# One-step normalisation, and the low halves of the attention weights moved from GpSimd to VectorE

## The chip, the cores and the metric

The kernel runs on one core of a Trainium2 chip. TensorE multiplies, VectorE, ScalarE and GpSimd do the work on rows and tiles, SyncE issues loads and stores; each engine has a queue of its own, run in order, and semaphores tie the queues together. The metric is the device time of one execution in microseconds, median of three runs. The profile is one execution of the same program.

## What is computed

3125 nodes with 256 features, 50000 directed edges sorted by target. The input is normalised; a graph network (sum over neighbours, two matrices, batch norms) and four layers of linear attention with feed-forward run on it; both are added to x, and eight experts with top-2 routing follow.

```python
def _layernorm(x, axis=-1, eps=1e-05):
    m = jnp.mean(x, axis=axis, keepdims=True)
    v = jnp.var(x, axis=axis, keepdims=True)
    return (x - m) / jnp.sqrt(v + eps)
...
        for i in range(DEPTH):
            h = _layernorm(x, ln1_g[i], ln1_b[i])
            x = x + _linear_attn(h, Wq[i], Wk[i], Wv[i], Wo[i], bo[i])
            h = _layernorm(x, ln2_g[i], ln2_b[i])
            x = x + (jax.nn.gelu(h @ W1[i] + b1[i], approximate=False) @ W2[i] + b2[i])
...
xn = _layernorm(x, axis=-1)
x = x + _L0_gnn_ref(xn, ...) + _L0_mix_ref(xn[None], ...)[0]
x = x + _L0_ffn_ref(_layernorm(x, axis=-1)[None], ...)[0]
```

## The kernel before

**Tiles.** The 3125 rows are 25 tiles of 125 (TT), in 5 groups of 5 (NG, TG). X, the running rows, stays on the chip. Products of single precision are made of three half-precision products: every operand is split into a high half and a low half (value times 64 minus its high half). ScalarE makes the high halves, in most places VectorE the low ones.

**Layers.** A loop over the four layers (L458 on GpSimd, L696 on TensorE, L1598 on VectorE) has two phases. Phase A goes over the groups for keys, queries, values and the context. Phase B goes over the groups in `step` (L674 and L1538): step g runs ff1 of group g in eight chunks m (two of 128 columns' products at a time lie in FFP), the attention output of group g+1, and ff2 of group g in five tiles j. In between lies the normalisation of the next things: U2 is the norm ahead of the feed-forward (of group g+1, in this step), U1 the norm ahead of the next layer's attention (of group g, done in the next step). Step 0 has no U1 norm to do, and the last step no group to come.

**One normalisation.** VectorE takes bn_stats per tile (L1520) and bn_aggr (L1525, "the moments"), then GpSimd's `rstd` (L365) makes v+eps (VE, L368), its power -1/2 (RS, L370) and mean\*r (MR, L372), all on 125x5 numbers; VectorE's `norm` (L1252) computes x\*r - mean\*r per tile; TensorE transposes (`turn`, L550), ScalarE scales and makes the high half (`ln_hi`), VectorE the low half (`ln_lo`, L1262). In a step VectorE does the norm of U1 between `gelu_lo(0)` and `gelu_lo(1)` (L1549), and TensorE needs gelu_lo(m-2) before chunk m.

**Edges.** The neighbour sum is spread over the 20 steps, six units each. For a unit SyncE loads a list of 512 edges (IDXR, `edges_of`, L284), GpSimd issues four indirect gathers of rows (`gathers`, L444), VectorE makes a one-hot (`one_hot`), and TensorE multiplies (`aggregate`, L636), one unit behind each of the chunks 1 to 6 of ff1. A list for the next step may be loaded when the unit in its slot has been aggregated in this step; SyncE waits for that ahead of each load.

**Weights of attention.** Wq, Wk, Wv, Wo of the next layer come in five pieces of 410 columns into one buffer STA, one per step. SyncE's queue in a step is `next_wa` (L311), then `edges_of` for the six lists of the next step. `next_wa` waits until the piece before has been split (wa_used). ScalarE makes the high half behind `ln_hi` of the step (`split_hi_a`), then GpSimd makes the low half in `split_a` (L416): STA times 64, minus the high half.

**GpSimd's queue in a step**: gathers of units 0 to 3 of the next step, `rstd(U2)`, gathers of units 4 and 5, `rstd(U1)`, `split_a`. TensorE waits at the top of a layer (L698) until all five pieces are split.

Of the kernel before, what the change touches and what calls it, by code (L numbers as in the profile page):

```python
# [19 lines left out]
F32 = mybir.dt.float32  # L20
# [33 lines left out]
W_UP = 64.0  # L54
# [9 lines left out]
WAS, WBS = WA // NG, WB // NG  # L64
# [5 lines left out]
def build(nc, a):  # L70
    ctx = ExitStack()
    with ctx:
        def sb(name, shape, dt):
            return ctx.enter_context(nc.sbuf_tensor(name, shape, dt))
# [123 lines left out]
        class Unit:  # L198
            def __init__(self, k):
                self.ST = sb(f"ST{k}", [TT, TG, 6], F32)  # L200
                self.MV = sb(f"MV{k}", [TT, TG, 2], F32)
                self.VE = sb(f"VE{k}", [TT, TG], F32)
                self.RS = sb(f"RS{k}", [TT, TG], F32)
                self.MR = sb(f"MR{k}", [TT, TG], F32)
                self.stats = sem(f"ln{k}_stats")
                self.moments = sem(f"ln{k}_moments")
                self.scales = sem(f"ln{k}_scales")
                self.h = sem(f"ln{k}_h")
                self.turned = sem(f"ln{k}_turned")
                self.hi = sem(f"ln{k}_hi")  # L210
                self.lo = sem(f"ln{k}_lo")

        UX, U1, U2, U3 = Unit("x"), Unit("1"), Unit("2"), Unit("3")

        names = """edge_consts dst_float list_step bn_step x_loaded xn_hl_hi xn_hl_lo xn_stored z_init ctx_scl fac ctx_turned k_sum consts consts0 prm0_loaded prm_loaded wa_loaded wa_used wa_split wb_loaded wb_used wb_split k_mm k_max v_hi q_max qv_mm qv_evac q_exp q_sum q_rinv q_norm q_turned q_hi q_lo ke ke_turned kt_hi kt_lo ctx_zero ctx_mm ctx_acc ctx_lo bo_loaded bo_up m_mm m_sum m_hi m_lo ao_mm ao_evac f1_mm g_hi g_lo f2_mm f2_evac eps_ready out_stored held dst_loaded cnt cnt_mm g_list list_ready consts1 bias_step oh_loc oh_done agg_mm agg_add gw_loaded zs z_turned zt t_mm t_evac t_stat bn_mv bn_b xhl_loaded xhl_used th_relu th_hi th_lo y_mm y_evac y_stat r_relu r_turned x1 x_in_loaded x_in_used x_plus mw_loaded mw_used mw_split rw_lo x_tok log_mm log rt comb cbg cb_turned ct cb_mm cb_add e1_mm eg_hi eg_lo e2_mm e_out""".split()
        S = {n: sem(n) for n in names}

        idx_loaded = [sem(f"idx_loaded{u}") for u in range(RING)]
# [140 lines left out]
        def _(pool):  # L359
# [5 lines left out]
            def rstd(U, u):  # L365

                hold(pool, U.moments, (u + 1) * TG)
                pool.tensor_scalar(U.VE[:, :], U.MV[:, :, 1], 1.0, EPS, ALU.mult, ALU.add).then_inc(U.scales, 1)  # L368
                pool.wait_ge(U.scales, 3 * u + 1)
                pool.tensor_tensor(U.RS[:, :], U.VE[:, :], EXPO[:TT, 0:TG], ALU.pow).then_inc(U.scales, 1)  # L370
                pool.wait_ge(U.scales, 3 * u + 2)
                pool.tensor_tensor(U.MR[:, :], U.MV[:, :, 0], U.RS[:, :], ALU.mult).then_inc(U.scales, 1)  # L372


            pool.memset(EXPO[:, :], -0.5).then_inc(S["consts0"], 1)
# [40 lines left out]
            def split_a(i, g):  # L416


                hold(pool, S["wa_split"], 3 * i + 1)
                pool.tensor_scalar(STA[:, :], STA[:, :], W_UP, 0.0, ALU.mult, ALU.add).then_inc(S["wa_split"], 1)  # L420
                pool.wait_ge(S["wa_split"], 3 * i + 2)
                pool.tensor_tensor(WAs[:, 1, ds(g * WAS, WAS)], STA[:, :], WAs[:, 0, ds(g * WAS, WAS)],
                                   ALU.subtract).then_inc(S["wa_split"], 1)
                hold(pool, S["wa_split"], 3 * i + 3)
                pool.sem_inc(S["wa_used"], 1)

            def split_b(i, g):

# [29 lines left out]
            with pool.Fori(0, L) as l:  # L458
# [22 lines left out]
                with pool.Fori(0, NG - 1) as g:  # L481
                    n = l * NG + g
                    gathers(n + 1, range(0, 4))
                    rstd(U2, n + 1)
                    gathers(n + 1, range(4, RING))
                    rstd(U1, n + NG)
                    split_a(n + NG, g)
                split_a(l * NG + 2 * NG - 1, NG - 1)
                gathers(l * NG + NG, range(EXTRA))
                rstd(U1, l * NG + 2 * NG - 1)  # L490

# [45 lines left out]
        def _(pe):  # L537
# [157 lines left out]

            with pe.Fori(0, L) as l:  # L696

                pe.wait_ge(S["wa_split"], 3 * (l * NG + NG))  # L698
                pe.wait_ge(S["f2_evac"], l * NG * TG + 1)
                def turn_k(n, m):  # L700

# [130 lines left out]
                aggregate(L * NG, u, (S["f2_evac"], L * NG * TG + 1))  # L832
            pe.wait_ge(S["gw_loaded"], 80)
            by_twos(pe, gnn1)
            pe.wait_ge(S["wa_split"], 3 * (L + 1) * NG)
            by_twos(pe, gnn2)

            def turn_r(g, u):
# [392 lines left out]
        def _(v):  # L1231
# [306 lines left out]
            def step(g, n, before, after, first=False):  # L1538
# [231 lines left out]
            n = 6  # L1770
# [157 lines left out]
```

## Time and profile before

| | us |
|---|---|
| median of three runs | 1856.6 (1850.58 to 1860.45) |
| the profiled execution | 1856.39 |
| its span, first to last instruction | 1854.6 |
| TensorE busy | 1535.4 (83%) |
| VectorE busy | 1227.2 (66%) |
| ScalarE busy | 972.2 (52%) |
| GpSimd busy | 753.4 (41%) |

In the page and the rows PE is TensorE, DVE VectorE, ACT ScalarE, POOL GpSimd, SPq SyncE's queue. An operation is told by its tile names as out<-in. A time in a timeline counts from the start of the span. What stands in brackets is the idle time of that engine ahead of the instruction and what ended it; "issue" is idle time that no wait of the profile explains. No engine is busy throughout, so the question at each place is which wait ends last there.

### The profile page before, as it was taken

What the parts mean: (1) busy time and instruction counts of PE and PEld (TensorE: products, weight loads), DVE (VectorE), ACT (ScalarE), POOL (GpSimd) and SP (SyncE); (2) the same over time, 40 slices, a digit from 0 to 9 for tenths busy, and PEclk for the clock granted to TensorE, in tenths of its full rate; (3) what the DMA queues carried; (4) which work ended last, traced back from release to release, by engine and by line L of the source; (5) the groups of instructions that cost most, each with busy time, mean ns of one, the idle gap of its engine ahead of it and who ended that gap; (6) DMA issues with size and microseconds to landing.
All of it is one profiled execution on the core that took longest, in us unless ns stands there. A gap on an engine that the chain in (4) does not pass through costs nothing.

```text
span 1854.6 us, 41308 instructions
## 1 busy us (share of the span) xinstructions
PE 1535.4 (83%) x11587; PEld 1249.1 (67%) x11587; DVE 1227.2 (66%) x3626; ACT 972.2 (52%) x2287; POOL 753.4 (41%) x900
## 2 busy tenths in 40 slices
PE   0278699988789998969998887998887778999998
PEld 0156588876568786648887665887764566777776
DVE  4789677758867775967776796766544575554554
ACT  2765455646456564545566454555546634444443
POOL 3243666632466652356664336665421140000000
PEclk9999899999889999979999997999998858998999
DMA  2121232220133221022331112387531210000000
GB/s 97 47 67 32 76 86 81 81 54 19 44 82 86 74 77 38 28 59 75 84 85 52 46 32 67 84 74 73 53 67 63 71 55 1 14 8 6 14 14 15
DMA packets 66227, 101.14 MB, mean 55 GB/s; under 512 B 27684, under 2 KB 47162, under 8 KB 66106
## 3 DMA queue, kind: packets, MB, share of 16 engines
q0 software_dynamic: 23424, 63.99, 16.0%
q1 hardware_dynamic: 42682, 35.69, 6.7%
q8 instruction: 57, 0.93, 0.2%
q14 instruction: 64, 0.52, 0.1%
HBM read 93.24 MB, written 6.40 MB: 54 GB/s over the span
## 4 chain that ended last, share of the span: by engine, by line
PE 45%; POOL 13%; DVE 13%; issue 11%; DMA 8%; ACT 7%; DVEq 1%; SPq 1%; POOLq 0%; ACTq 0%
PE TM L567 19%; PE FFP L567 18%; POOL KV L451 8%; PE TM L643 3%; DMA QS<-in_x 2%; POOL RS L370 2%; PE PT L717 2%; ACT PT L967 2%; DMA X<-in_x 2%; ACT FT L965 2%; DMA QN<-xn_hl 1%; ACT HID L1029 1%; DVE QS L1255 1%; DVE H L1255 1%; DVE ST L1520 1%
## 5 line engine op out<-in xcount | busy, mean ns | idle before, releaser
L451 POOL DMA_INDIRECT KV<-xn_hl,IDXR x488 | 468.6, 960 | 252.0 <-issue 164.0
L567 PE MATMUL FFP<-FT,WBs 128*128 (+2 forms) x1920 | 288.0, 302 | 25.4 <-DVE HID L1535 14.7
L567 PE MATMUL TM<-WBs,HID 128*125 128x256 f16 x2400 | 278.5, 274 | 20.1 <-DVE X L1515 20.1
L567 PEld LDWEIGHTS TM<-WBs,HID 128*125 128x125 f16 x2400 | 264.6, 137 | 26.6 <-issue 13.7
L567 PEld LDWEIGHTS FFP<-FT,WBs 128*128 128x128 f16 x1920 | 188.6, 99 | 104.8 <-DVE HID L1535 18.8
L1078 ACT ACTIVATE HID<-FFP,PRM 128x375 f16<-128x375 f32 x320 | 168.2, 526 | 145.1 <-PE FFP L567 145.1
L965 ACT ACTIVATE FT<-PT,PRM 128x250 f32 (+3 forms) x240 | 132.4, 552 | 213.0 <-PE PT L559 213.0
L1535 DVE TENSOR_TENSOR HID<-FFP,HID 128x375 f16<-128x375 f32 x320 | 145.7, 478 | 56.8 <-ACT FFP L1080 55.7
L1208 ACT ACTIVATE HID<-FFP,EB 128x375 f16<-128x375 f32 (+1 forms) x160 | 83.7, 523 | 152.0 <-PE FFP L567 152.0
L567 PE MATMUL TM<-KV,HID 128*125 128x256 f16 (+1 forms) x1200 | 154.7, 277 | 6.0 <-DVE X L1843 3.9
L1080 ACT ACTIVATE FFP<-FFP,PRM 128x375 f32<-128x375 f32 x320 | 159.5, 498 | 0.0
L567 PE MATMUL TM<-WAs,FT 128*125 128x512 f16 x600 | 147.7, 389 | 12.7 <-DVE QS L1466 12.2
L567 PE MATMUL FFP<-FT,KV 128*128 (+2 forms) x960 | 146.6, 304 | 0.3 <-issue 0.3
L567 PEld LDWEIGHTS TM<-KV,HID 128*125 128x125 f16 x1200 | 133.3, 138 | 19.7 <-DVE X L1821 11.7
L466 POOL TENSOR_TENSOR QN<-QS,RINV 125x256 f32<-125x256 f32 x100 | 59.0, 615 | 211.6 <-DVE RINV L1478 211.6
L1515 DVE SCALAR_TENSOR_TENSOR X<-TM,X 125x256 f32 (+1 forms) x200 | 83.1, 417 | 79.8 <-PE TM L589 63.0
L1821 DVE SCALAR_TENSOR_TENSOR X<-TM,Z,X 125x256 f32 (+1 forms) x200 | 92.6, 477 | 60.8 <-PE TM L567 60.6
L643 PE MATMUL TM<-KV,OH 128*125 128x256 f16 x976 | 128.1, 275 | 4.1 <-DMA KV<-xn_hl,IDXR 2.9
L967 ACT ACTIVATE PT<-PT,PRM 128x250 f32<-128x250 f32 (+1 forms) x240 | 126.5, 527 | 0.0
L1262 DVE TENSOR_TENSOR FT<-PT,FT 128x500 f32 (+1 forms) x132 | 77.5, 587 | 69.8 <-ACT PT L967 69.3
L567 PEld LDWEIGHTS FFP<-FT,KV 128*128 128x128 f16 (+1 forms) x960 | 94.5, 100 | 41.3 <-issue 7.8
L559 PE MATMUL PT<-IDF,H 125*128 125x125 f32 x290 | 52.2, 322 | 81.3 <-DVE FT L1262 42.2
(227 smaller groups left out, 2720.2 us busy)
## 6 DMA issues: line engine op xcount, KB each, us to landing
STB<-in_wb SPq DMA_DIRECT2D x20, 410.0 KB, 3.4
KV<-xn_hl,IDXR POOLq DMA_INDIRECT x488
STA<-in_wa SPq DMA_DIRECT2D x25, 205.0 KB, 3.0
WBs<-in_mw SPq DMA_DIRECT2D x5, 819.5 KB, 4.3
X<-in_x SPq DMA_DIRECT2D x5, 625.0 KB
xn_hl<-KV SPq DMA_DIRECT2D x5, 625.0 KB
QS<-in_x SPq DMA_DIRECT2D x5, 625.0 KB
out<-X SPq DMA_DIRECT2D x5, 625.0 KB
```

The lines of the kernel that those rows point to most:

```text
L451: pool.indirect_dma_start(out=GAT[:, r, c, :], out_offset=None, in_=a["xn_hl"], in_offset=bass.IndirectOffsetOnAxis(ap=IDXR[:, r, 2 * c:2 ...
L567: last = pe.matmul(out, lhs(x, k), rhs(y, k), start=(k == 0 and s == 0), stop=(not more and k == chunks - 1 and s == len(PASSES) - 1))
L643: last = pe.matmul(TM[:TT, u % 2, :D], OH[:, u, c, :], GAT[:, u, c, s * D:(s + 1) * D], start=(c == 0 and s == 0), stop=(c == EC - 1 and s ...
L965: act.activation(ft(0, c, g * GT + off, w), ps, ACT.Identity, bias=bias[:, c:c + 1], scale=scale[:, c:c + 1]).then_inc(U.hi, 1)
L967: act.activation(ps, ps, ACT.Identity, bias=bias[:, c:c + 1], scale=scale[:, c:c + 1]).then_inc(U.hi, 1)
L1078: act.activation(HID[:, 0, m, off:off + w], ps, ACT.Gelu, bias=PRM[:, 8 + m:9 + m], scale=1 / W_UP).then_inc(S["g_hi"], 1)
L1080: act.activation(ps, ps, ACT.Gelu, bias=PRM[:, 8 + m:9 + m], scale=1 / W_UP).then_inc(S["g_hi"], 1)
L1208: act.activation(HID[:, 0, 2 * q + m, off:off + w], ps, ACT.Gelu, bias=EB1[:, ds(e * KC + m, 1)], scale=1 / W_UP).then_inc(S["eg_hi"], 1)
L1262: v.tensor_tensor(FT[:, 1, :, ds(g * GT + off, w)], PT[:, i % 2, 0:500].rearrange("p (c w) -> p c w", c=KC)[:, :, :w], FT[:, 0, :, ds(g * ...
L1515: v.scalar_tensor_tensor(x, TM[:TT, j % 2, :D], scale, x, ALU.mult, ALU.add).then_inc(evac, 1)
L1535: v.tensor_tensor(HID[:, 1, m, off:off + w], FFP[:, 2 * (m % 2) + p, :w], HID[:, 0, m, off:off + w], ALU.subtract).then_inc(S["g_lo"], 1)
L1821: v.scalar_tensor_tensor(xt_, TM[:TT, j % 2, :D], CB[:, :, :].rearrange("p t e -> p (t e)")[:, ds(g * (TG * E) + e + j * E, 1)], xt_, ALU. ...
```

## The change

The norm becomes (x - mean) times r on VectorE, so mean\*r (MR) goes from `rstd`. In the layers `split_a` goes from GpSimd; VectorE makes the low half in one instruction at the end of each step, STA times 64 minus the high half, and releases the piece (wa_used). In the prologue GpSimd still splits the first layer's pieces. TensorE's waits for the split weights wait for wa_used. A semaphore wa_step, for GpSimd's two steps in the prologue, is added to the list of names (left out below).

```diff
--- before.py
+++ after.py
@@ -201,7 +201,6 @@
                 self.MV = sb(f"MV{k}", [TT, TG, 2], F32)
                 self.VE = sb(f"VE{k}", [TT, TG], F32)
                 self.RS = sb(f"RS{k}", [TT, TG], F32)
-                self.MR = sb(f"MR{k}", [TT, TG], F32)
                 self.stats = sem(f"ln{k}_stats")
                 self.moments = sem(f"ln{k}_moments")
                 self.scales = sem(f"ln{k}_scales")
@@ -212,7 +211,7 @@
 
         UX, U1, U2, U3 = Unit("x"), Unit("1"), Unit("2"), Unit("3")
 
...
         S = {n: sem(n) for n in names}
 
         idx_loaded = [sem(f"idx_loaded{u}") for u in range(RING)]
@@ -366,10 +365,8 @@
 
                 hold(pool, U.moments, (u + 1) * TG)
                 pool.tensor_scalar(U.VE[:, :], U.MV[:, :, 1], 1.0, EPS, ALU.mult, ALU.add).then_inc(U.scales, 1)
-                pool.wait_ge(U.scales, 3 * u + 1)
+                pool.wait_ge(U.scales, 2 * u + 1)
                 pool.tensor_tensor(U.RS[:, :], U.VE[:, :], EXPO[:TT, 0:TG], ALU.pow).then_inc(U.scales, 1)
-                pool.wait_ge(U.scales, 3 * u + 2)
-                pool.tensor_tensor(U.MR[:, :], U.MV[:, :, 0], U.RS[:, :], ALU.mult).then_inc(U.scales, 1)
 
 
             pool.memset(EXPO[:, :], -0.5).then_inc(S["consts0"], 1)
@@ -416,13 +413,11 @@
             def split_a(i, g):
 
 
-                hold(pool, S["wa_split"], 3 * i + 1)
-                pool.tensor_scalar(STA[:, :], STA[:, :], W_UP, 0.0, ALU.mult, ALU.add).then_inc(S["wa_split"], 1)
-                pool.wait_ge(S["wa_split"], 3 * i + 2)
+                hold(pool, S["wa_split"], i + 1)
+                pool.tensor_scalar(STA[:, :], STA[:, :], W_UP, 0.0, ALU.mult, ALU.add).then_inc(S["wa_step"], 1)
+                pool.wait_ge(S["wa_step"], i + 1)
                 pool.tensor_tensor(WAs[:, 1, ds(g * WAS, WAS)], STA[:, :], WAs[:, 0, ds(g * WAS, WAS)],
-                                   ALU.subtract).then_inc(S["wa_split"], 1)
-                hold(pool, S["wa_split"], 3 * i + 3)
-                pool.sem_inc(S["wa_used"], 1)
+                                   ALU.subtract).then_inc(S["wa_used"], 1)
 
             def split_b(i, g):
 
@@ -484,8 +479,6 @@
                     rstd(U2, n + 1)
                     gathers(n + 1, range(4, RING))
                     rstd(U1, n + NG)
-                    split_a(n + NG, g)
-                split_a(l * NG + 2 * NG - 1, NG - 1)
                 gathers(l * NG + NG, range(EXTRA))
                 rstd(U1, l * NG + 2 * NG - 1)
 
@@ -695,7 +688,7 @@
 
             with pe.Fori(0, L) as l:
 
-                pe.wait_ge(S["wa_split"], 3 * (l * NG + NG))
+                pe.wait_ge(S["wa_used"], l * NG + NG + 1)
                 pe.wait_ge(S["f2_evac"], l * NG * TG + 1)
                 def turn_k(n, m):
 
@@ -832,7 +825,7 @@
                 aggregate(L * NG, u, (S["f2_evac"], L * NG * TG + 1))
             pe.wait_ge(S["gw_loaded"], 80)
             by_twos(pe, gnn1)
-            pe.wait_ge(S["wa_split"], 3 * (L + 1) * NG)
+            pe.wait_ge(S["wa_used"], (L + 1) * NG + 1)
             by_twos(pe, gnn2)
 
             def turn_r(g, u):
@@ -1250,10 +1243,10 @@
                     v.bn_aggr(U.MV[:, j, :], U.ST[:, j, :]).then_inc(U.moments, 1)
 
             def norm(U, u, src, dst):
-                v.wait_ge(U.scales, 3 * u + 3)
+                v.wait_ge(U.scales, 2 * u + 2)
                 for j in range(TG):
-                    v.tensor_scalar(dst(j), src(j), U.RS[:, j:j + 1], U.MR[:, j:j + 1], ALU.mult,
-                                    ALU.subtract).then_inc(U.h, 1)
+                    v.tensor_scalar(dst(j), src(j), U.MV[:, j, 0:1], U.RS[:, j:j + 1], ALU.subtract,
+                                    ALU.mult).then_inc(U.h, 1)
 
             def ln_lo(U, u, g, pairs=(0, 1, 2)):
                 for i in pairs:
@@ -1592,6 +1585,9 @@
                 st1(3)
                 st1(4)
                 moments(U1, n + NG)
+                v.wait_ge(S["wa_split"], n + NG + 1)
+                v.scalar_tensor_tensor(WAs[:, 1, ds(g * WAS, WAS)], STA[:, :], W_UP, WAs[:, 0, ds(g * WAS, WAS)],
+                                       ALU.mult, ALU.subtract).then_inc(S["wa_used"], 1)
 
             for u in range(EXTRA):
                 one_hot(0, u)
```

GpSimd, end of a step inside the loop over steps: units 4 and 5, then U1's statistics. L451 is the gather, L422 the split's subtraction. Before:

```order
L451 DMA KV<-xn_hl,IDXR 128x512 x3
L232 ISA
L368 TENSOR_SCALAR VE<-MV 125x5 [waits ln1_moments]
L369 ISA
L370 TENSOR_TENSOR RS<-VE,EXPO 125x5 [waits ln1_scales]
L371 REGISTER_ALU
L372 TENSOR_TENSOR MR<-MV,RS 125x5 [waits ln1_scales]
L420 TENSOR_SCALAR STA<-STA 128x410 [waits wa_split]
L422 ISA [waits wa_split]
L422 TENSOR_TENSOR WAs<-STA,WAs 128x410
```

After:

```order
L446 DMA KV<-xn_hl,IDXR 128x512 x3
L231 ISA
L367 TENSOR_SCALAR VE<-MV 125x5 [waits ln1_moments]
L368 ISA
L369 TENSOR_TENSOR RS<-VE,EXPO 125x5 [waits ln1_scales]
```

MR and the split are gone behind U1's power, and the next in the queue are the gathers of the following step.

VectorE, the same place, from U1's moments to its normalisation in the next step (HID<-FFP is gelu_lo(0)). Before:

```order
L1525 BN_AGGR MV<-ST 125x2 x4
L1638 REGISTER_ALU
L1638 COMPARE_AND_BRANCH
L1534 ISA
L1535 TENSOR_TENSOR HID<-FFP,HID 128x375 [waits g_hi]
L1534 REGISTER_ALU
L1535 TENSOR_TENSOR HID<-FFP,HID 128x250 [waits g_hi]
```

After:

```order
L1518 BN_AGGR MV<-ST 125x2 x4
L1588 REGISTER_ALU
L1589 ISA [waits wa_split]
L1589 SCALAR_TENSOR_TENSOR WAs<-STA,WAs 128x410
L1634 REGISTER_ALU
L1634 COMPARE_AND_BRANCH
L1527 ISA
L1528 TENSOR_TENSOR HID<-FFP,HID 128x375 [waits g_hi]
```

One wait for ScalarE's half and one instruction now stand between the moments and gelu_lo(0).

## Rows read from the trace of the kernel before

**Rows 1.** Page, chain that ended last: shares of the span by engine
```profile
PE 45%; POOL 13%; DVE 13%; issue 11%; DMA 8%; ACT 7%; DVEq 1%; SPq 1%; POOLq 0%; ACTq 0%
```

**Rows 2.** Waits: engine, line waited, releaser: us in total, times, longest us
```profile
DVE QS L1255 <- POOL MR L372: 57.6, 20, 5.4
```

**Rows 3.** Timeline, TensorE: start us, us, instruction, count [idle before, releaser]
```profile
241.99 1.02 PE L559 MATMUL PT<-IDF,QS 125*128 125x125 f32 x8
...
256.19 1.77 PE L567 MATMUL FFP<-FT,WBs 128*128 x12 [0.39 <-DVE HID L1535]
...
1279.56 2.42 PE L567 MATMUL FFP<-FT,WBs 128*128 x12 [2.43 <-DVE HID L1535]
...
1301.13 1.21 PE L559 MATMUL PT<-IDF,QS 125*128 125x125 f32 x8 [1.36 <-DVE QS L1255]
...
1316.42 1.77 PE L567 MATMUL FFP<-FT,WBs 128*128 128x375 f16 x12 [0.63 <-DVE HID L1535]
```

**Rows 4.** Timelines, TensorE, SyncE's queue, GpSimd: first list of step 0, then step 3
```profile
213.69 1.04 PE L643 MATMUL TM<-KV,OH 128*125 128x256 f16 x8
...
214.90 12.69 SPq L291 DMA_DIRECT2D IDXR<-in_edges  x6
...
217.35 0.95 POOL L451 DMA_INDIRECT KV<-xn_hl,IDXR  x1 [5.44 <-PE TM L643]
...
333.42 1.03 PE L643 MATMUL TM<-KV,OH 128*125 128x256 f16 x8
...
334.90 1.06 POOL L422 TENSOR_TENSOR WAs<-STA,WAs 128x410 f32 x1 [0.22 <-POOL STA L420]
...
336.37 0.34 SPq L313 DMA_DIRECT2D STA<-in_wa  x1
...
337.70 10.46 SPq L291 DMA_DIRECT2D IDXR<-in_edges  x6
...
340.34 1.06 POOL L451 DMA_INDIRECT KV<-xn_hl,IDXR  x1 [4.38 <-PE TM L643]
```

**Rows 5.** Timelines, GpSimd and VectorE, same step: U2's first statistic, U2's moments
```profile
360.35 0.20 POOL L368 TENSOR_SCALAR VE<-MV 125x5 f32<-125x5 f32 x1
...
356.43 0.45 DVE L1525 BATCH_NORM_AGGREGATE MV<-ST 125x2 f32<-125x6 f32 x5 [0.15 <-DVE ST L1520]
```

**Rows 6.** VectorE, U1's moments and norm: timeline; its tiles (ns min/median/max); start of layer
```profile
331.76 0.44 DVE L1525 BATCH_NORM_AGGREGATE MV<-ST 125x2 f32<-125x6 f32 x5
...
334.34 2.42 DVE L1255 TENSOR_SCALAR H<-X,RS,MR 125x256 f32 x5 [0.79 <-POOL MR L372]
...
L1255 DVE TENSOR_SCALAR H<-X,RS,MR x5: 396/401/1047, 334.3 to 336.4; 125x256 f32 x5
...
412.53 1.70 DVE L1255 TENSOR_SCALAR H<-X,RS,MR 125x256 f32<-125x256 f32 x5 [0.19 <-POOL MR L372]
```

**Rows 7.** Timelines, VectorE and GpSimd at one time: token part, prologue; a short STT
```profile
1475.62 1.83 DVE L1716 SCALAR_TENSOR_TENSOR KV<-WBs,KV 128x1639 f16<-128x1639 f32 x1
...
1475.90 1.62 POOL L368 TENSOR_SCALAR VE<-MV 125x5 f32<-125x5 f32 x1 [8.69 <-DVE MV L1250]
...
21.36 1.75 DVE L1288 TENSOR_TENSOR KV<-X,KV 125x256 f16<-125x256 f32 x5
...
21.92 1.21 POOL L370 TENSOR_TENSOR RS<-VE,EXPO 125x5 f32<-125x5 f32 x1
...
364.73 0.41 DVE L1515 SCALAR_TENSOR_TENSOR X<-TM,X 125x256 f32 x1
```

**Rows 8.** Groups by line, GpSimd: count | busy us, mean ns | idle before us
```profile
L372 POOL TENSOR_TENSOR MR<-MV,RS 125x5 f32<-125x5 f32 x50 | 9.9, 199 | 3.9
```

**Rows 9.** Timeline, TensorE: transposes of the first U2 group, second layer
```profile
512.31 1.78 PE L559 MATMUL PT<-IDF,QS 125*128 125x125 f32 x8 [4.58 <-DVE QS L1255]
```

**Rows 10.** Timeline, TensorE: start of the second layer
```profile
410.89 3.37 PE L567 MATMUL FFP<-FT,WAs 128*128 128x375 f16 x24 [2.17 <-issue]
```

More of the change, by code:

```diff
@@ L213, in build @@
         UX, U1, U2, U3 = Unit("x"), Unit("1"), Unit("2"), Unit("3")
-        names = """edge_consts dst_float list_step bn_step x_loaded xn_hl_hi xn_hl_lo xn_stored z_init ctx_scl fac ctx_turned k_sum consts consts0 prm0_loaded prm_loaded wa_loaded wa_used wa_split wb_loaded wb_used wb_split k_mm k_max v_hi q_max qv_mm qv_evac q_exp q_sum q_rinv q_norm q_turned q_hi q_lo ke ke_turned kt_hi kt_lo ctx_zero ctx_mm ctx_acc ctx_lo bo_loaded bo_up m_mm m_sum m_hi m_lo ao_mm ao_evac f1_mm g_hi g_lo f2_mm f2_evac eps_ready out_stored held dst_loaded cnt cnt_mm g_list list_ready consts1 bias_step oh_loc oh_done agg_mm agg_add gw_loaded zs z_turned zt t_mm t_evac t_stat bn_mv bn_b xhl_loaded xhl_used th_relu th_hi th_lo y_mm y_evac y_stat r_relu r_turned x1 x_in_loaded x_in_used x_plus mw_loaded mw_used mw_split rw_lo x_tok log_mm log rt comb cbg cb_turned ct cb_mm cb_add e1_mm eg_hi eg_lo e2_mm e_out""".split()
+        names = """edge_consts dst_float list_step bn_step x_loaded xn_hl_hi xn_hl_lo xn_stored z_init ctx_scl fac ctx_turned k_sum consts consts0 prm0_loaded prm_loaded wa_loaded wa_used wa_step wa_split wb_loaded wb_used wb_split k_mm k_max v_hi q_max qv_mm qv_evac q_exp q_sum q_rinv q_norm q_turned q_hi q_lo ke ke_turned kt_hi kt_lo ctx_zero ctx_mm ctx_acc ctx_lo bo_loaded bo_up m_mm m_sum m_hi m_lo ao_mm ao_evac f1_mm g_hi g_lo f2_mm f2_evac eps_ready out_stored held dst_loaded cnt cnt_mm g_list list_ready consts1 bias_step oh_loc oh_done agg_mm agg_add gw_loaded zs z_turned zt t_mm t_evac t_stat bn_mv bn_b xhl_loaded xhl_used th_relu th_hi th_lo y_mm y_evac y_stat r_relu r_turned x1 x_in_loaded x_in_used x_plus mw_loaded mw_used mw_split rw_lo x_tok log_mm log rt comb cbg cb_turned ct cb_mm cb_add e1_mm eg_hi eg_lo e2_mm e_out""".split()
         S = {n: sem(n) for n in names}
```

## Prediction

> **What bounds the kernel now.** I read the chain of work that ended last, then who waited for whom, then timelines of single engines at a few places in the layers. The profiled execution took 1856.4 us (span 1854.6), practically the median of 1856.6, so the sum is made against 1856.4.
>
> The chain lies 45% on TensorE, but 13% on GpSimd, which does no matmul [rows 1]. So GpSimd holds others up at certain points. Twenty normalisations of U2 (one per group and layer) waited 57.6 us for GpSimd's last statistic, up to 5.4 us each [rows 2]. That wait is VectorE's; what counts is how much of it reaches TensorE.
>
> To price that I compare step 0 of a layer with the later steps, which run nearly the same instructions. I measure from U2's transposes inside ff2 to the fourth chunk (m=3) of the next step's ff1. There are 16 such stretches, four per layer. The first goes from 241.99 to 256.19, 14.20 us, the last from 1301.13 to 1316.42, 15.29 us [rows 3]. The four that begin in a step 0 take 14.20, 14.18, 14.19 and 14.36 us, the other twelve 14.70 to 16.04; all 16 sum to 239.7 us. The rest of a step is TensorE's work and the same everywhere, but for one slow load (below).
>
> Why is step 0 better? There the first edge list is loaded as soon as its slot is free: the first aggregation lasts from 213.69 to 214.73, SyncE issues the list at 214.90, GpSimd's first gather runs at 217.35, 2.6 us after the aggregation. In later steps SyncE first stands in its queue at the load of the next weight piece, until GpSimd has split the last one. The split ends at 334.90 + 1.06 = 335.96, the piece is issued at 336.37, the list at 337.70, and the gather runs at 340.34, though the aggregation had ended at 333.42 + 1.03 = 334.45: 5.9 us instead of 2.6 [rows 4]. Sixteen gathers follow back to back, so U2's statistics start at 360.35, while VectorE had the moments at 356.43 + 0.45 = 356.88 [rows 5]. The 3.3 us lost at the list are the 3.4 us of wait.
>
> And the split does a second thing. It runs beside U1's normalisation, whose five tiles take 2.42 us there; four of them take 0.40 us and one 1.05 us; at the start of a layer, where GpSimd is idle, the five take 1.70 us [rows 6]. The long tile is over just after the split is (335.96). So the split costs VectorE some 0.65 us ahead of the gelu_lo that the chunk m=3 waits for.
>
> **The change part by part.**
>
> *The split leaves GpSimd in the layers (20 pieces).* The piece is then released by VectorE right behind the moments: these end at 331.76 + 0.44 = 332.20 [rows 6], the new instruction before 333; SyncE has the piece and the list's start value behind it by about 334.3 (the same 1.3 us as between 336.37 and 337.70), and the aggregation's end at 334.45 becomes the last wait. Each step then does as step 0: U2's scales come 3.3 us earlier, ahead of the transposes, and what is late next is ScalarE and VectorE behind these, as in step 0. That brings 14.2 us. Beyond step 0, the 0.65 us of VectorE go too, and with them the 0.39 us for which TensorE stands at m=3 even there [rows 3]; more can't be had, as TensorE is then the last. So 16 x 13.8 = 220.8, and 239.7 - 220.8 = **18.9 us**. Bounds: 12.5 us at 14.2 each, and nothing if the lists do not move (a rival).
>
> *The added instruction on VectorE.* No row shows it: 256 columns of this operation took 0.41 us, 1639 columns 1.83 us [rows 7]; 410 lie between 0.46 (by columns) and 0.66 (the short row by columns); I take 0.57. It stands ahead of gelu_lo(0), where VectorE now waits for ScalarE and after it for GpSimd's scales, so these cover most of it. ScalarE's half of the piece is made before the last residuals, so the new wait for it costs nothing; queued behind it are gelu_lo(0) and U1's normalisation.
>
> But it touches GpSimd. A 0.2 us statistic begun at 1475.90 took 1.62 us and ended with VectorE's 1639-column instruction, which has two SBUF inputs [rows 7]. U1's first statistic would start about 0.2 us into the new instruction and lose some 0.35 us. The Trainium skill, "SBUF — State Buffer", section "Who interferes with whom", says that such an instruction and a GpSimd instruction that reads SBUF exclude each other, and whichever came first keeps the port to its end. This row agrees.
>
> *mean\*r goes.* It takes 0.2 us [rows 8], with the hand-over 0.28 us per group. For U1 in the layers 0.28 stands against the 0.35 just named: 0, as 0.65 us already covers the 0.39 at m=3. For the first U2 of each layer TensorE idles (4.58 us before the transposes in the second layer [rows 9]): 4 x 0.28 = **1.1 us**. In the prologue loads end last, in the token part VectorE is busy until the scales are there: 0, at most 10 x 0.28 = 2.8 us. The norm itself swaps two operations on the same tile: 0.
>
> *The start of a layer.* TensorE now also waits for the last piece, which stands behind two more stats, the moments and 0.57 us, about 411.0 in the first layer; today it starts at 410.89 after a pause of 2.17 us that waits for nothing the profile shows [rows 10]. VectorE starts the last group's normalisation at 412.53 today, just after the scales and two one-hots [rows 6]; with 0.57 us ahead of these, about 0.34 us later, and the next layer's maxima, exps and transposes hang on it. Three such borders: a loss of **1.0 us**; bounds 0, and 3 x 1.9 = 5.7 us if the pause begins only after the new wait. Behind the fourth border loads take longer.
>
> *The slow load.* Once, in the last layer, a list landed late and TensorE stood 2.43 us at a chunk and 1.36 us before U2's transposes [rows 3], 3.8 us. With lists 3.3 us earlier I count half, **2.0 us**; bounds 0 and 3.8.
>
> Sum: -18.9 - 1.1 + 1.0 - 2.0 = -21.0; 1856.4 - 21.0 = **1835.4 us**.
>
> **The rivals.**
>
> *The lists do not move.* If SyncE is held by the slot or its own register loads, the gather stays 5.9 us behind. Then only the normalisation's 0.65 + 0.28 - 0.35 = 0.58 us counts, up to each stretch's own gap at m=3: 4 x (0.39 + 3 x 0.58) = 8.5. With -1.1 + 1.0: 1847.8 us. For it: the margin, 334.3 against 334.45, is thin. Against: in step 0, with no piece ahead, the list follows the aggregation by 0.2 us.
>
> *The normalisation stays slow.* If the long tile has another cause, 14.2 us per stretch remain: -12.5 - 1.1 + 1.0 - 2.0 = -14.6, 1841.8 us. For it: VectorE's own register loads lie near there. Against: the tile ends with the split.
>
> *VectorE stands behind GpSimd (slower).* If the new instruction comes up after GpSimd has begun U1's scales and has to wait out the 1.2 us power, gelu_lo(0) ends 1.9 us later and TensorE stands about 1.2 us at m=2: 16 x (13.8 + 1.2) = 240.0, +0.3; at three borders 1.2 us more, +3.6; with +1.0 - 1.1 that is +3.8: 1860.2 us. It decides the sign from about 1.2 us per stretch. The page's section named above would have it so, for the first to issue keeps the port. Against: at 21.36 five VectorE subtractions with two SBUF inputs took their usual 1.75 us while GpSimd's power at 21.92 took its usual 1.21 us beside them [rows 7].
>
> *All of it is free.* No loss at the borders, the slow load wholly hidden, the prologue's 2.8 us gained: -18.9 - 1.1 - 3.8 - 2.8 = -26.6, 1829.8 us.
>
> **How the numbers follow.** Forecast 0.56, normalisation stays slow 0.16, lists do not move 0.13, VectorE behind GpSimd 0.06, all free 0.09. By its bounds at the borders and the slow load the forecast spreads over 1832 to 1842. The three runs of before lie 10 us apart (1850.6 to 1860.5), which moves a median by some 3 us. Eight in ten take in the second rival, most of the free case and the first rival's time, with those 3 us: 1827 to 1850. A measurement of this kernel can tell about 0.5% (9.3 us) from no change, so faster means below 1847.1: the forecast, the second rival, the free case and a little of the first, less what the runs' spread may take away, 0.79; within 0.16; slower 0.05.
>
> **What would show it.** On GpSimd, every step's first gather within 2.7 us of the first aggregation's end, U2's statistics right behind the moments, and U1's first statistic stretched to about 0.5 us. On SyncE, the list behind the aggregation and no longer 1.3 us behind the piece. On VectorE, U1's five tiles in 1.7 us in the steps. On TensorE, all 16 stretches at 13.8 us, with no gap at m=3. At the layers' starts, the maxima 0.3 us later. I am wrong if the stretches stay at 15, if gelu_lo(0) begins more than 0.8 us later, or if a layer starts 2 us later.

## The result and the profile after

Ten runs of each kernel: before 1858.1 us (1847.7 to 1865.5), after **1838.4 us** (1832.0 to 1843.9). The ratio is 0.9899, with a 95% interval of 0.9872 to 0.9926. The profiled execution took 1840.4 us (span 1838.6) against 1856.4 (1854.6), so 16.0 us less; 21.0 had been forecast. On another chip the same kernel came to a ratio of 0.9933 (0.9905 to 0.9960). The time lies in the stated range and the sign is as forecast; two terms of the sum are wrong, and a gain was not foreseen at all.

From the page the chain of work that ended last, from the waits the row that answers to [rows 2]:

```profile
PE 57%; DVE 11%; ACT 11%; issue 8%; DMA 6%; POOL 4%; DVEq 1%; ACTq 0%; SPq 0%; POOLq 0%
```

```profile
DVE QS L1248 <- POOL RS L369: 37.7, 20, 6.8
```

GpSimd's share of the chain fell from 13% to 4% [rows 1]. VectorE still waits for U2's scales, 37.7 us instead of 57.6. TensorE itself waits for the normalisation behind them in five places, as before: at the first U2 group of each layer (4.39 to 6.27 us) and behind the slow list (2.78). What the steps gained shows in the length of the stretches. The timelines of step 3 in the first layer, in the order TensorE, SyncE's queue, GpSimd, VectorE, answer to [rows 3 to 6]:

```profile
322.41 1.02 PE L552 MATMUL PT<-IDF,QS 125*128 125x125 f32 x8
...
329.75 3.38 PE L560 MATMUL FFP<-FT,WBs 128*128 x24 [0.62 <-DVE FT L1255]
332.96 1.04 PE L636 MATMUL TM<-KV,OH 128*125 128x256 f16 x8
...
336.30 1.76 PE L560 MATMUL FFP<-FT,WBs 128*128 x12
...
331.97 0.34 SPq L312 DMA_DIRECT2D STA<-in_wa  x1
334.16 12.71 SPq L290 DMA_DIRECT2D IDXR<-in_edges  x6
...
331.38 0.37 POOL L367 TENSOR_SCALAR VE<-MV 125x5 f32<-125x5 f32 x1 [2.79 <-DVE MV L1518]
331.84 1.19 POOL L369 TENSOR_TENSOR RS<-VE,EXPO 125x5 f32<-125x5 f32 x1
336.81 1.06 POOL L446 DMA_INDIRECT KV<-xn_hl,IDXR  x1 [3.78 <-PE TM L636]
...
356.85 0.20 POOL L367 TENSOR_SCALAR VE<-MV 125x5 f32<-125x5 f32 x1
...
330.74 0.45 DVE L1518 BATCH_NORM_AGGREGATE MV<-ST 125x2 f32<-125x6 f32 x5
331.11 0.58 DVE L1589 SCALAR_TENSOR_TENSOR WAs<-STA,WAs 128x410 f32 x1
...
333.20 1.71 DVE L1248 TENSOR_SCALAR H<-X,MV,RS 125x256 f32 x5
...
355.14 0.45 DVE L1518 BATCH_NORM_AGGREGATE MV<-ST 125x2 f32<-125x6 f32 x5 [0.15 <-DVE ST L1513]
```

The first aggregation ends at 332.96 + 1.04 = 334.00, the list is issued 0.16 us later and the gather runs 2.8 us behind the aggregation (5.9 before). U2's first statistic starts 1.3 us behind its moments (355.59) and no longer 3.5. The new instruction takes 0.58 us, the five tiles of U1's norm 1.71. TensorE reaches m=3 without a gap, at 336.30 - 322.41 = 13.89 us, but now has one of 0.62 us at m=0.

Where the 16.0 us of the two profiled executions lie: the 16 stretches give 239.7 - 222.7 = -17.0; between the stretches, the section with the slow list's chunk -1.5 and the one ahead of it -0.3; the three layer borders (from m=3 of the last step to U2's transposes in the next layer) +6.4, as 133.02, 133.10 and 132.34 became 135.19, 134.85 and 134.80; the end of the last layer (from its transposes of Z to the first product of the token part) 9.26 to 5.16, -4.1; all else +0.5.

The border, after and before. Timelines of TensorE, the first ff2 tile of the last step, then the start of the next layer, which answers to [rows 10]:

```profile
391.26 0.43 PE L552 MATMUL PT<-IDF,H 125*128 125x125 f32 x2 [2.83 <-DVE FT L1255]
391.53 4.45 PE L560 MATMUL TM<-WBs,HID 128*125 128x256 f16 x24
...
409.52 4.84 PE L560 MATMUL FFP<-FT,WAs 128*128 128x375 f16 x24 [2.51 <-DVE WAs L1589]
```

```profile
394.65 0.43 PE L559 MATMUL PT<-IDF,H 125*128 125x125 f32 x2 [2.83 <-DVE FT L1262]
394.92 2.79 PE L567 MATMUL TM<-WBs,HID 128*125 128x256 f16 x24
```

The stretches view of the same place after (us; busy of PE, PEld, DVE, ACT and POOL; granted clock; DMA):

```profile
388.50:391.20 2.70, 0.00 (x0) 0.00 (x0) 1.15 (x3) 2.70 (x7) 0.00 (x0) 1.00 0.00 0
391.50:395.80 4.30, 4.30 (x26) 4.30 (x25) 1.10 (x2) 3.92 (x8) 0.00 (x0) 0.60 0.04 6
395.90:398.50 2.60, 2.60 (x26) 2.60 (x25) 0.42 (x1) 0.00 (x0) 0.00 (x0) 1.00 0.60 186
```

TensorE stood 2.83 us ahead of the same tile in both kernels. After it, the granted clock was 0.60 on the mean over the tile, most of it at the lower level (1.2 of 2.4 GHz), and the tile took 4.45, 4.24, 4.11 and 4.45 us in the four layers; before, 2.79, 2.79, 2.78 and 4.20. In the first three that is 4.4 of the 6.4 us. The next layer's first product starts behind a pause of 2.51 us instead of 2.17, and in the first border it ran at the lower clock as well (4.84 us, 3.37 in the two others). At the end of the second and third border the last wait is GpSimd's: U2's first statistic (816.36 in the second) starts right behind a gather, 2.2 us after its moments (814.20).

The end of the last layer. GpSimd and TensorE before, then after:

```profile
1334.85 0.55 POOL L420 TENSOR_SCALAR STA<-STA 128x410 f32<-128x410 f32 x1 [20.07 <-ACT WAs L953]
...
1337.63 1.07 POOL L451 DMA_INDIRECT KV<-xn_hl,IDXR  x1 [1.19 <-issue]
...
1354.19 1.94 PE L643 MATMUL TM<-KV,OH 128*125 128x256 f16 x8 [2.88 <-DMA KV<-xn_hl,IDXR]
```

```profile
1320.05 0.95 POOL L446 DMA_INDIRECT KV<-xn_hl,IDXR  x1 [0.30 <-issue]
...
1338.71 2.00 PE L636 MATMUL TM<-KV,OH 128*125 128x256 f16 x16 [1.62 <-DVE OH L1391]
```

Before, the last eight gathers were queued on GpSimd behind the split of the last piece, which waited 20.07 us for ScalarE's half, and TensorE then waited 2.88 us for them. After, they are done 18 us ahead of their use.

The slow list is still there (SyncE, GpSimd, TensorE):

```profile
1256.83 14.04 SPq L290 DMA_DIRECT2D IDXR<-in_edges  x6
...
1266.60 1.06 POOL L446 DMA_INDIRECT KV<-xn_hl,IDXR  x1 [10.75 <-PE TM L636]
...
1289.06 1.64 PE L552 MATMUL PT<-IDF,QS 125*128 125x125 f32 x8 [2.78 <-DVE QS L1248]
```

Its gather comes 9.8 us after its issue (8.8 before). TensorE stands 1.16 us at a chunk instead of 2.43, but 2.78 ahead of the transposes instead of 1.36, and the stretch behind takes 15.39 us.

### The profile page after: what moved, and what is told of

Read it like the earlier page. It is cut to its first block, busy times and chain, and to the rows that moved or that the text cites. A ratio compares the mean times of both kernels' runs of the same rounds, so it can differ in the third digit from the quotient of the medians.

```text
span 1838.6 us, 41109 instructions
## 1 busy us (share of the span) xinstructions
PE 1540.4 (84%) x11587; PEld 1253.4 (68%) x11587; DVE 1230.2 (67%) x3646; ACT 971.6 (53%) x2287; POOL 714.4 (39%) x805
## 4 chain that ended last, share of the span: by engine, by line
PE 57%; DVE 11%; ACT 11%; issue 8%; DMA 6%; POOL 4%; DVEq 1%; ACTq 0%; SPq 0%; POOLq 0%
PE FFP L560 24%; PE TM L560 21%; PE TM L636 6%; ACT PT L960 3%; ACT FT L958 3%; DMA QS<-in_x 2%; POOL KV L446 2%; DMA X<-in_x 2%; PE PT L552 2%; PE PT L710 2%; DVE X L1508 1%; ACT HID L1022 1%; PE TM L881 1%; DVE ST L1513 1%; PE PT L612 1%
## 5 line engine op out<-in xcount | busy, mean ns | idle before, releaser
L560 PE MATMUL TM<-WBs,HID 128*125 128x256 f16 x2400 | 283.8, 277 | 10.7 <-DVE X L1508 10.7
L560 PEld LDWEIGHTS TM<-WBs,HID 128*125 128x125 f16 x2400 | 270.8, 139 | 15.3 <-issue 13.7
```

The source lines that it names most:

```text
L560: last = pe.matmul(out, lhs(x, k), rhs(y, k), start=(k == 0 and s == 0), stop=(not more and k == chunks - 1 and s == len(PASSES) - 1))
```

## The experiments

In the text "late" stretches are the nine that begin in steps 1 to 3 of the first three layers, where no slow list comes in; before they mean 15.25 us, after 13.90. Stretches that begin in step 0 of these three layers mean 14.19 before and 13.63 after. Each ratio is to the kernel before on the same chip. There were four chips, with medians of the kernel before of 1858.1, 1853.3 (mr_only, split_only, lists_first, lists_late), 1855.1 (pool_tt, stt_twice, last_ff2, lo_early) and 1857.2 (the others). The changed kernel ran on the first and the last alone, so its median can be set against those of the two other chips only roughly; the late stretches of either kernel agree within 0.07 us between its two traces.

| kernel | ratio (95%) | median us | gather behind aggregation, steps 2 and 3, us | slowest tile of U1's norm, ns | late stretches | step 0 |
|---|---|---|---|---|---|---|
| before | 1 | 1858.1 | 5.9 to 7.0 | 1050 | 15.25 | 14.19 |
| after | 0.9899 (0.9872 to 0.9926) | 1838.4 | 2.6 to 2.8 | 414 | 13.90 | 13.63 |
| mr_only | 0.9946 (0.9929 to 0.9963) | 1845.8 | 5.2 to 5.6 | 1052 | 14.26 | 13.94 |
| split_only | 0.9901 (0.9876 to 0.9925) | 1835.0 | 2.6 | 414 | 14.01 | 13.64 |
| lists_first | 0.9937 (0.9912 to 0.9961) | 1842.6 | 2.7 | 1055 | 14.17 | 14.21 |
| lists_late | 0.9975 (0.9955 to 0.9996) | 1847.7 | 6.0 to 6.3 | 414 | 14.46 | 13.62 |
| pool_tt | 0.9908 (0.9879 to 0.9936) | 1838.2 | 2.7 | 1052 | 14.13 | 14.06 |
| stt_twice | 0.9930 (0.9902 to 0.9957) | 1839.1 | 2.6 to 2.8 | 415 | 13.87 | 13.66 |

**One part alone: no mean\*r** (mr_only), on the kernel before.

```diff
-  pool.tensor_tensor(U.MR[:, :], U.MV[:, :, 0], U.RS[:, :], ALU.mult).then_inc(U.scales, 1)
...
-  v.tensor_scalar(dst(j), src(j), U.RS[:, j:j + 1], U.MR[:, j:j + 1], ALU.mult, ALU.subtract)
+  v.tensor_scalar(dst(j), src(j), U.MV[:, j, 0:1], U.RS[:, j:j + 1], ALU.subtract, ALU.mult)
```

> The kernel before, and of the change only the normalisation without mean*r; the split stays on GpSimd and SyncE's order stays. Theory (the lists of edges come 3.3 us late, and only the split's place decides that): the lists stay late, but U2's scales come 0.28 us earlier in the 12 late stretches (3.4 us) and at the four first U2 groups (1.1 us), so about 1853 to 1855 us against 1858.1, the 16 stretches sum to about 236 us (before 239.7, changed kernel 222.7). Rival (mean*r was itself what held U2 and U1 up): the 16 stretches fall below 228 us and the time below 1847 us. Rival (GpSimd's end is hidden whichever way): 1858 us, stretches at 239.7.

It gained more than expected: 7.5 us in the median, late stretches 1.0 us shorter instead of about 0.3. The lists stay late, so this is not their cure. What the expectation left out is that 0.28 us counts at more than one place: at U2's scales, at the split behind U1's (so the list comes earlier too, 5.2 to 5.6 us behind the aggregation), and at U1's norm. And the three gaps of 1.6 to 1.7 us at m=3, where GpSimd's backlog of gathers held up U1's scales, are 0.21, 0.42 and none: 4.4 of the 9.4 us by which the 16 stretches fell. How much each place gives by itself, no run shows.

**The other part alone: the split on VectorE** (split_only), the changed kernel with MR put back.

```diff
+  pool.tensor_tensor(U.MR[:, :], U.MV[:, :, 0], U.RS[:, :], ALU.mult).then_inc(U.scales, 1)
...
-  v.tensor_scalar(dst(j), src(j), U.MV[:, j, 0:1], U.RS[:, j:j + 1], ALU.subtract, ALU.mult)
+  v.tensor_scalar(dst(j), src(j), U.RS[:, j:j + 1], U.MR[:, j:j + 1], ALU.mult, ALU.subtract)
```

> The changed kernel with GpSimd's mean*r kept and the old form of the normalisation: of the change only the split on VectorE. Theory: the lists are issued right behind the first aggregation as in the changed kernel, the 16 stretches sum to 223 to 225 us, the first U2 group of each layer loses 0.2 to 0.3 us, so 1839 to 1843 us against 1838.4 of the changed kernel and 1858.1 of the one before. Rival (mean*r carries half of the gain): 1848 us, stretches near 231 us. For TensorE's clock: the first ff2 tile of a layer's last step took 2.79 us in three layers of the kernel before and 4.1 to 4.45 us in all four of the changed one; if the change in the stretches brought that on, it is 4.1 or more here too.

The median is 4 us under the expected 1839 to 1843; the ratio is that of the whole change, and the sum of the stretches, 224.0, is in the range given. So the split carries the gain, and mean\*r, worth 7 us by itself, adds nothing that can be measured on top: both take the same waits away. The first ff2 tile took 3.98, 3.94, 2.78 and 4.39 us here, so it is not slow in all four layers whenever the split is on VectorE.

**The lists by themselves** (lists_first), on the kernel before.

```diff
   with sp.Fori(0, NG - 1) as g:
-      next_wa(l, g)
       edges_of(l * NG + g + 1)
+      next_wa(l, g)
```

> The kernel before with one thing changed: SyncE issues a step's edge lists ahead of the load of the next weight piece; the split stays on GpSimd, mean*r too. Theory (the late lists are two thirds of the gain, the split beside U1's norm the rest): every step's first list follows the first aggregation by 0.2 to 0.5 us as in step 0, the 16 stretches take 14.2 us each as those of step 0 do, 227 in sum, with a gap of 0.39 us left at m=3; 1845 to 1847 us. Rival (the split's 1.6 us on GpSimd's queue and on the port is the whole cause): stretches stay near 15.0, sum near 239, 1857 us. Rival (lists alone give it all): 221 to 223, 1839 us. First ff2 tile of the last step: 4.1 us or more if full stretches bring on the lower clock, 2.8 if not.

The wait in `next_wa` also became a `hold`, a wait and a count. Timelines of step 3, first layer, TensorE, SyncE, GpSimd, VectorE:

```profile
332.83 1.04 PE L643 MATMUL TM<-KV,OH 128*125 128x256 f16 x8
...
334.04 12.99 SPq L291 DMA_DIRECT2D IDXR<-in_edges  x6
...
333.76 1.07 POOL L422 TENSOR_TENSOR WAs<-STA,WAs 128x410 f32 x1 [0.22 <-POOL STA L420]
336.55 1.06 POOL L451 DMA_INDIRECT KV<-xn_hl,IDXR  x1 [1.73 <-PE TM L643]
...
333.20 2.43 DVE L1255 TENSOR_SCALAR H<-X,RS,MR 125x256 f32 x5 [0.22 <-POOL MR L372]
```

With the order of SyncE's queue alone changed, the gather follows the aggregation by 2.7 us and the late stretches take 14.17 us, the 14.2 that were expected, though the split still runs and the norm still takes 2.43 us. So the place of the lists in SyncE's queue is enough for 1.1 of the 1.35 us per late stretch. The median, 1842.6 us, lies a little under the 1845 to 1847 expected. The first ff2 tile took 2.79 us in all four layers.

**The lists held back** (lists_late), the changed kernel.

```diff
+  next_wa(l, 0)
+  edges_of(l * NG + 1)
-  with sp.Fori(0, NG - 1) as g:
+  with sp.Fori(1, NG - 1) as g:
+      hold(sp, S["f1_mm"], (l * NG + g) * 16 + 6)
       next_wa(l, g)
```

> The changed kernel, but in steps 1 to 3 of a layer SyncE first waits until TensorE has finished the third ff1 chunk (m=2) of that step before it issues the weight piece and then the lists: the lists are as late as before, and nothing else is undone. Theory: U2's scales are late again, so the 12 later stretches go back to about 14.5 us while the four of step 0 stay at 13.6: sum near 229 us, time 1845 to 1849 us. Rival (the split beside the norm was the cause and the lists are a bystander): stretches stay at 13.8, 1838 us. First ff2 tile of the last step: 2.8 us again if the fuller stretches bring on the lower clock, 4.1 or more if they have no part in it.

Step 3 of the first layer again, TensorE, SyncE, GpSimd:

```profile
332.35 1.03 PE L639 MATMUL TM<-KV,OH 128*125 128x256 f16 x8
...
336.73 9.55 SPq L290 DMA_DIRECT2D IDXR<-in_edges  x6
...
339.42 1.06 POOL L449 DMA_INDIRECT KV<-xn_hl,IDXR  x1 [6.43 <-DMA IDXR<-in_edges]
```

As the theory had it: 14.46 us in each late stretch, 13.62 from step 0, 1847.7 us. Late lists cost 0.56 us per late stretch here, half of the 1.1 that lists_first gave back. The likely reason is that the split and mean\*r no longer stand behind them on GpSimd; no run isolates it. The first ff2 tile took 4.26 to 4.43 us in all four layers, so short stretches do not bring on its lower clock.

**The split's work beside the norm** (pool_tt), the changed kernel with two idle operations on GpSimd.

```diff
+  def dummy(i):
+      hold(pool, S["dum"], 2 * i + 2)
+      pool.tensor_scalar(SCR, SCR, W_UP, 0.0, ALU.mult, ALU.add).then_inc(S["dum"], 1)
+      hold(pool, S["dum"], 2 * i + 3)
+      pool.tensor_tensor(SCH, SCR, SCH, ALU.subtract).then_inc(S["dum"], 1)
...
   rstd(U1, n + NG)
+  dummy(l * (NG - 1) + g)
```

> The changed kernel, and on GpSimd behind U1's scales in steps 0 to 3 the two operations that the split had there, on scratch data: nobody waits for them. Theory: they run beside U1's normalisation in the next step, whose five tiles take 2.35 us instead of 1.71 because one tile waits for GpSimd; the lists stay on time (first gather 2.6 to 2.9 us behind the first aggregation); the 16 stretches rise from 13.8 to 14.0 to 14.2 us, 3 to 6 us in all, so 1841 to 1844. Rival (the long tile of the kernel before had another cause): the norm stays at 1.71 us, stretches at 13.8, 1838 us.

U1's norm, all executions of the line, after and in pool_tt (ns: least, median, most):

```profile
L1248 DVE TENSOR_SCALAR H<-X,MV,RS x150: 381/406/414, 27.9 to 1504.6; 125x256 f32<-125x256 f32 x80, 125x256 f32 x70
```

```profile
L1259 DVE TENSOR_SCALAR H<-X,MV,RS x150: 381/405/1052, 27.4 to 1505.7; 125x256 f32<-125x256 f32 x80, 125x256 f32 x70
```

Two operations for which nobody waits bring the long tile back, and the stretches from 13.90 to 14.13 (step 0: 13.63 to 14.06). So the long tile is GpSimd's doing. The time, 1838.2, does not show the 1841 to 1844 that were expected: 4.8 us in the sum of the stretches are within what executions differ by. The Trainium skill, "SBUF — State Buffer", section "Who interferes with whom", says that `tensor_scalar`, which the norm is made of, can enter a mode of VectorE that takes the port pair shared with GpSimd, and that whichever engine issues first then keeps the pair for its whole instruction while the other stands. The tile of 1.05 us, in each of the four kernels whose GpSimd subtracts beside the norm and in none of the four others, agrees with that; in pool_tt's step 3 the tile begins 0.2 us behind the subtraction and ends 0.15 us behind its end.

**The new instruction twice** (stt_twice).

```diff
+  v.scalar_tensor_tensor(WAs[:, 1, ds(g * WAS, WAS)], STA[:, :], W_UP, WAs[:, 0, ds(g * WAS, WAS)], ALU.mult, ALU.subtract)
...
   v.scalar_tensor_tensor(WAs[:, 1, ds(g * WAS, WAS)], STA[:, :], W_UP, WAs[:, 0, ds(g * WAS, WAS)], ALU.mult, ALU.subtract)
```

> The changed kernel with VectorE's new instruction made twice in each step (the first time to no use): 0.58 us more on VectorE ahead of gelu_lo(0), and U1's first statistic held off as long. Theory: VectorE's own waits cover it in the steps (stretches 13.8 to 14.1 us), the three layer borders lose 0.5 us each: 1840 to 1843 us. Rival (VectorE is the last behind a step's end): each stretch grows by 0.58 to 1.2 us, 1848 us or more.

VectorE and GpSimd in step 3, and TensorE at the next layer's start:

```profile
329.83 0.58 DVE L1589 SCALAR_TENSOR_TENSOR WAs<-STA,WAs 128x410 f32 x1
330.45 0.58 DVE L1592 SCALAR_TENSOR_TENSOR WAs<-STA,WAs 128x410 f32 x1
330.98 0.88 DVE L1528 TENSOR_TENSOR HID<-FFP,HID 128x375 f16<-128x375 f32 x2
...
330.56 1.53 POOL L369 TENSOR_TENSOR RS<-VE,EXPO 125x5 f32<-125x5 f32 x1
...
408.87 3.37 PE L560 MATMUL FFP<-FT,WAs 128*128 128x375 f16 x24 [3.13 <-DVE WAs L1592]
```

The late stretches stay at 13.87 us, so in the steps the cover is worth at least another 0.58 us. At the layer's start the pause grows from 2.51 to 3.13, but the waits behind it take that up: the borders, 134.76, 134.83 and 134.53 us, are no longer than the changed kernel's 134.76 to 135.19, and the 0.5 us each that were expected are not there. And beside VectorE's instruction it is GpSimd that is held up (its power takes 1.53 us instead of 1.19), not VectorE.

**The last piece off the layer's start** (top_free): columns that only the product with Wo reads. The wait at a layer's top is for four pieces, the one for the fifth stands ahead of that product, and `piece` is the new instruction, moved there from the last step's end.

```diff
-  pe.wait_ge(S["wa_used"], l * NG + NG + 1)
+  pe.wait_ge(S["wa_used"], l * NG + NG)
...
+  hold(pe, S["wa_used"], l * NG + NG + 1)
...
   normalise(U1, n4 + NG, NG - 1, H1)
+  piece(n4, NG - 1)
```

> The changed kernel, and at the start of a layer TensorE waits for four pieces of the new weights only; the fifth is made by VectorE behind U1's normalisation and waited for ahead of the product with Wo. Theory: TensorE's pause of 2.51 us there falls to the 2.1 to 2.2 us of the kernel before, and the maxima of the first keys come 0.3 to 0.6 us earlier: 1 to 2 us over three borders, 1836 to 1838, so to be seen in the trace alone. Rival (the pause is the loop's own): 2.51 us stay.

```profile
408.65 3.37 PE L560 MATMUL FFP<-FT,WAs 128*128 128x375 f16 x24 [2.14 <-issue]
```

TensorE's pause falls to 2.14 us, and the three borders take 134.39, 134.29 and 134.37 us against 134.84, 134.76 and 134.78 of the unaltered kernel on that chip: 0.44 us each go with the instruction's place. The median is 1840.2 us (ratio 0.9898, 0.9868 to 0.9928) against 1843.0 there; the 1836 to 1838 expected had started from the first chip's 1838.4. The first ff2 tile was at 4.1 to 4.3 us in all four layers.

**Both kernels once more** (after_again, before_again).

> The changed kernel once more, for a second trace. If its lower clock at the first ff2 tile of a layer's last step (four of four in the first trace) belongs to the kernel, the tile takes 4.1 us or more in all four layers again, the time is 1838 us and the borders take 134.8 to 135.2 us; if it is chance, some of them take 2.8 us and those borders about 133.1.

> The kernel before once more, for a second trace. If the clock there belongs to the kernel, the first ff2 tile of the last step takes 2.8 us in the first three layers again and 4.2 us in the fourth, and the borders 132.3 to 133.1 us; if it is chance, another pattern. From its last gathers to the end the time should differ by some us from the first trace, as that part does between all the traces so far.

The tile took 4.19, 4.00, 4.05 and 2.79 us in the changed kernel, 4.02, 2.79, 2.79 and 4.29 in the one before. So it is not fixed in either. Over all traces with the pause of 2.83 us, it took over 3.9 us in 26 of 32 cases where VectorE makes the split and in 5 of 16 where GpSimd does: the lower clock is commoner there with the change, without a reason that these runs show. The end of the last layer took 9.1 to 10.1 us in all four traces with the split on GpSimd and 5.0 to 5.8 in all ten with it on VectorE, so that gain belongs to the change.

**The pause itself** (last_ff2), the changed kernel.

```diff
-  if before:
+  if before and after:
       turn(U1, n + NG - 1, H1, ..., (2,))
   ff2(l, n, 0, banks[0])
+  if before and not after:
+      turn(U1, n + NG - 1, H1, ..., (2,))
```

> The changed kernel, and in a layer's last step TensorE makes the first ff2 tile ahead of U1's last two transposes instead of behind them, where it stands 2.83 us for VectorE's low half. Theory: the tile starts right behind gelu_lo of the last chunk, about 2.2 us earlier in each of four layers, and without the pause its clock does not fall, 2.8 us instead of 4.1 to 4.45: 9 to 15 us, 1824 to 1830. Rival (the lower clock hangs on something ahead of the pause): it still takes 4 us or more, gain 9 us at most, 1830. Rival (the pause only moves behind the tile): 1838.

```profile
388.36 2.83 PE L560 MATMUL TM<-WBs,HID 128*125 128x256 f16 x24 [0.77 <-DVE HID L1530]
...
404.95 5.04 PE L560 MATMUL FFP<-FT,WAs 128*128 128x375 f16 x24 [2.51 <-DVE WAs L1591]
```

0.9836 (0.9794 to 0.9878), 1819.5 us. Without the pause the tile takes 2.83 us in all four layers, and the borders 130.8 to 131.1. The lower clock then came at the next layer's first product, 5.04, 4.79 and 3.37 us in the three borders, without lengthening them by as much. The borders and the section behind the last stretch are 15.7 us shorter than in the first trace of the changed kernel; some of the 19 us between the medians is chance and the other chip: from the experts' first product to the end this trace took 318.3 us, all others 321 to 326.5.

**The gap at m=0** (lo_early), the changed kernel.

```diff
+  lo2(2)
   out(3)
   st1(2)
-  lo2(2)
   out(4)
```

> The changed kernel, and VectorE makes U2's last low half (the one that the next step's first chunk waits for) ahead of the fourth ff2 residual and its statistics instead of behind them. Theory: the gap of 0.37 to 0.81 us ahead of the chunk m=0, which all 16 stretches of the changed kernel still have but one, goes: stretches at 13.2 to 13.4 us, 6 to 8 us, so 1830 to 1833. Rival (U1's moments come later by as much and the gap moves to m=2 or m=3): 1838.

0.9846 (0.9806 to 0.9886), 1824.1 us, less than the 1830 to 1833 expected. The gap goes and the late stretches fall to 13.33 us. That is 7 us of the 14; its borders, 133.1 us each with the tile at 2.8 us, are another 5.4, which one trace does not show to be the edit's doing.

**All three together** (best).

> The changed kernel with three further edits together: U2's last low half ahead of the fourth ff2 residual, the first ff2 tile of a layer's last step ahead of U1's last transposes, and at the start of a layer TensorE waits for four pieces of the new weights only (the fifth, columns that only the product with Wo reads, is made by VectorE behind U1's normalisation and waited for ahead of that product). Theory: the first two gave 14 and 19 us by themselves and lie in different steps, the third gives back the 0.3 to 0.7 us at each of three borders: 1838 - 14 - 19 - 1.5 = 1804 us, 1800 to 1812. Rival (they share their gain): 1818 us.

0.9806 (0.9778 to 0.9833), 1822.1 us where the changed kernel took 1843.0. The expectation added the two gains whole and missed by 18 us. Some 5 of them are the base, 1843.0 on this chip and not 1838. Both gains had counted the clock at the borders, and the end of last_ff2's trace was the shortest of all. The slow list's section and the stretch behind it took 32.26 and 17.10 us, but 32.48 and 16.99 in the changed kernel's trace on this chip too. Best beats both kernels, but its interval overlaps that of last_ff2.

## Why the prediction was right, and where it was wrong

**Right: the lists.** Step 0 was the right model for the other steps. lists_first gives the 14.2 us without touching the split, lists_late takes back 0.56 of the 1.35 us. The margin of 334.3 against 334.45 held: the aggregation's end is the last wait (334.00, list at 334.16). One detail was off: in step 1 the gather came 4.2 to 4.4 us behind the aggregation, without cost to TensorE.

**Right: the split beside the norm**, 1.71 us instead of 2.42; pool_tt shows that GpSimd's two operations are the cause. **Right: the new instruction**, 0.58 us for 0.57, covered in the steps; U1's first statistic took 0.37 us, not 0.5.

**Nearly right: 13.8 us per stretch.** The 15 stretches ahead of the one that the slow list reaches went from 224.4 to 207.3 us, where 15 x 13.8 are 207.0. But the step "more can't be had, as TensorE is then the last" was wrong: a gap of 0.25 to 0.81 us was left at m=0 in 15 of the 16, and lo_early took it away. The trace of before has such a gap in step 0 already:

```profile
249.08 3.37 PE L567 MATMUL FFP<-FT,WBs 128*128 x24 [0.39 <-DVE FT L1262]
```

The 13.8 is luck in part: step 0 fell to 13.63 and the others stopped at 13.9, and the two misses cancel. The 0.39 us at m=3 were worth 0.57 in step 0 (14.19 to 13.62), as a product without a wait starts ahead of the end that the profile gives for the one before (in the first stretch after, 256.88 against 256.01 + 1.04).

**Wrong: the start of a layer, +1.0 us.** It measured +6.4 in the first pair of traces and +4.7 in the second. The price of the instruction's place was well sized (0.34, by top_free 0.44, though a second copy cost nothing more), but the term left out what TensorE's clock does behind the pause of 2.83 us. That pause stood in the trace of before, with full clock behind it in three layers of four, and was taken as fixed.

**Wrong: the slow load, half of 3.8 us.** Issued 3.1 us earlier against TensorE's work, it took 1 us longer to its gather. The wait mostly moved, from the chunk to the transposes and the stretch behind: 1.5 us came back in its section and 1.6 were lost against 13.8 in the next stretch, nothing in all.

**Wrong: "behind the fourth border loads take longer"**, a term of 0. TensorE waited there for the last gathers, which were queued behind the split on GpSimd: -4.1 us. This and the lost 5.4 at the borders nearly offset each other, so it is luck that the sum came closer than its terms.

**mean\*r.** Nothing that the ratios show on top of the split, as the sum had it but for 1.1 us. Those were the first groups of the layers, where the way from U2's first statistic to the norm became 0.2 us shorter each, not 0.28 (1.88 to 1.69 us in the second layer). That it is worth 7 us without the split, the prediction did not see.

**The rivals.** "The lists do not move" and "the normalisation stays slow" fell by the rows of step 3. "All of it is free" fell by the borders. "VectorE stands behind GpSimd" did not come about: in the 20 pieces the new instruction began ahead of U1's statistics, and GpSimd was held up instead, as in stt_twice. On the other order there are only two cases, in the last step of best and of top_free: a conversion on GpSimd begins 0.11 us earlier by the profile, and yet it is the one that is stretched, 0.74 us instead of 0.24, while VectorE's instruction takes 0.58 and 0.57. So there the first to begin was not the one that went through, other than the prediction's rule has it; GpSimd's times are rough, and two cases settle little.

## What to carry to other kernels

When the steps of a loop take different times for the same work, the best step is a measured bound for the others; look for what stands in a queue ahead of the late transfer, since here the order of two issues on SyncE gave 1.1 of the 1.35 us per late stretch, though the edit was meant to move work. Two cures of one wait do not add up: price each by what is left when the other is in. A pause of TensorE, even one that a change leaves alone, can have a second price in the clock behind it (31 of 48 tiles here), and the order of two instructions took both away at that place.

## What was not expected of the hardware

Behind the same pause of 2.83 us the same 24 matmuls took 2.8 us or 3.9 to 5.3, in one kernel and between executions; with a pause of 0.77 us there, 2.83 in eight of eight. What tips it stays open in these runs. VectorE's instruction with two SBUF inputs stretched GpSimd's power on 125x5 numbers from 1.19 to 1.53 us.
